# The hull of slope lines: relu chains over diagonal products, lines in SBUF, and three lines on GpSimd

### What does this kernel compute?

```python
def _L3_ffn_ref(x, Wt, bt, sl_cvx, of_cvx, sl_ccv, of_ccv, alpha, Wc, bc, Wg, bg, Wd, bd):
    B, S, D_MODEL, FFN, P = (8, 2048, 128, 512, 8)
    ...
    s = jax.nn.sigmoid(alpha)
    def blk_fn(xx):
        t = jnp.max(xx[:, None, :] + Wt[None, :, :], axis=-1) + bt
        z = t[:, :, None]
        cvx = jnp.max(z * sl_cvx[None] + of_cvx[None], axis=-1)
        ccv = jnp.min(z * sl_ccv[None] + of_ccv[None], axis=-1)
        return s * cvx + (1.0 - s) * ccv
    trop = jax.lax.map(blk_fn, xb).reshape(T, FFN)
    classical = jax.nn.gelu(xf @ Wc + bc, approximate=False)
    g = jax.nn.sigmoid(xf @ Wg + bg)
    fused = g * trop + (1.0 - g) * classical
    out = fused @ Wd + bd
```

### What was edited?

Line 0 to 4 of the convex side are no longer made one by one from the second unit on. With the slopes' differences on the diagonal of 128x128 matrices, TensorE multiplies the tile into PSUM, ScalarE takes a relu of it with the difference of the offsets as its bias, TensorE adds the next diagonal product, and so on, four relus and five products for five lines. Lines 5 to 7 of that side are GpSimd's, in rings in SBUF. The concave side's first line is a diagonal product in PSUM too, and its other seven are ScalarE's, in a ring of four lines in SBUF. The states now lie in PSUM, and only the last step of a side writes `hull`. The first unit still has 14 steps. GpSimd builds the 24 diagonals earlier, while VectorE adds four small table steps, and one `d` of tile 1 moves from ScalarE's chain to VectorE. The merge of `pool_max` moves from the second unit to the first.

```diff
@@ -312,7 +312,7 @@
         G = arena_gates[2:4] + mask_gates[2:4]
         hull = lay(2, 2, HALF, to=0)
 
-        F1_ACT = 118
+        F1_ACT = 117
         BASE_ACT = 1
         KP = 51
         CHAINS = ((0, 0, D), (1, 0, F1_ACT))
@@ -337,7 +337,47 @@
         c_ps = sem("c_ps"); c_read = sem("c_read");
         chain_ps = sem("chain_ps"); chain_act = sem("chain_act")
         row_of_x = sem("row_of_x"); max_step = sem("max_step"); merged = sem("merged")
-        line_ps = sem("line_ps"); line_used = sem("line_used"); base_ready = sem("base_ready"); rest_ready = sem("rest_ready"); 
+        rest_ready = sem("rest_ready"); diag_ready = sem("diag_ready")
+        base_ready = sem("base_ready"); base_ps = sem("base_ps"); line_made = sem("line_made"); pool_line = sem("pool_line")
+        hull_step = sem("hull_step"); hchain_ps = sem("hchain_ps"); hchain_act = sem("hchain_act")
+        CHAINED = 5
+        step_slope = W["b0"][:, 0:FT * (CHAINED + 1)].rearrange("p (f k) -> p f k", f=FT)
+        step_offs = W["b0"][:, FT * (CHAINED + 1):FT * 2 * CHAINED].rearrange("p (f k) -> p f k", f=FT)
+        HU = 2 * FT
+        FIRST_OPS = [(0, p) for p in range(1, 5)] + [(1, 1)] + [(0, p) for p in range(5, PP)] + [(1, p) for p in range(2, PP)]
+        UNIT_OPS = [(0, CHAINED), (0, CHAINED + 1), (1, 1), (0, CHAINED + 2)] + [(1, p) for p in range(2, PP)]
+        hull_ops = [(u, side, p) for u in range(HU) for side, p in (UNIT_OPS if u else FIRST_OPS)]
+        act_lines = [o for o in hull_ops if o[1] or not o[0]]
+        pool_lines = [o for o in hull_ops if not o[1] and o[0]]
+        STEP = {o: i + 1 for i, o in enumerate(hull_ops)}
+        SIDE_DONE = {(u, side): STEP[u, side, PP - 1] for u in range(HU) for side in range(2)}
+        CHAIN_ORDER = [(1, 0), (1, 1), (1, 2), (2, 0), (1, 3), (2, 1), (1, 4)]
+        RELU_ORDER = [(1, 0), (1, 1), (1, 2), (2, 0), (1, 3), (2, 1)]
+        for u in range(1, HU):
+            CHAIN_ORDER += [c for c in ((u + 1, 2), (u + 2, 0), (u + 1, 3), (u + 2, 1), (u + 1, 4)) if c[0] < HU]
+            RELU_ORDER += [c for c in ((u + 1, 2), (u + 2, 0), (u + 1, 3), (u + 2, 1)) if c[0] < HU]
+        CHAIN_AT = {c: i + 1 for i, c in enumerate(CHAIN_ORDER)}
+        RELU_AT = {c: i + 1 for i, c in enumerate(RELU_ORDER)}
+        LR = 4
+        line_ring = [W["w1e"][:, 0:HALF], W["w1e"][:, HALF:N], arena[:, 6 * HALF:7 * HALF],
+                     emptied[:, :, :].rearrange("p b c -> p (b c)")[:, 0:HALF]]
+        xn_flat = xn[:, :, :].rearrange("p t d -> p (t d)")
+        pool_ring = [[res[:, HALF:N], pool_max[:, 0:HALF], pool_max[:, HALF:N]], [xn_flat[:, 0:HALF], xn_flat[:, HALF:N], res[:, 0:HALF]]]
+        diag_homes = ([W["w1m"][:, k * P:(k + 1) * P] for k in range(4)] + [W["w2m"][:, k, :] for k in range(4)] +
+                      [W["win"][:, k * P:(k + 1) * P] for k in range(5)] + [W["woutT"][:, k * P:(k + 1) * P] for k in range(2)] +
+                      [W[w][:, 0:P] for w in ("W0T", "W1n", "W2n", "wlin", "wqT", "wkT", "WVu", "vbias", "blin")])
+        def diag(f, k):
+            return diag_homes[f * (CHAINED + 1) + k]
+        def hull_unit(u):
+            return u // 2, slice(u % 2 * HALF, (u % 2 + 1) * HALF)
+        def upper_state(u):
+            return ps[:, 2 * (u % 2):2 * (u % 2) + 2, :].rearrange("p b n -> p (b n)")
+        lower_state = ps[:, 4:6, :].rearrange("p b n -> p (b n)")
         fuse_step = sem("fuse_step"); fused_ready = sem("fused_ready")
         bd_added = sem("bd_added"); f_ps = sem("f_ps"); x_summed = sem("x_summed")
 
@@ -466,6 +506,16 @@
                 pool.partition_all_reduce(a["S"], a["smax"], P, bass.bass_isa.ReduceOp.max).then_inc(a["S_ready"], 1)
             max_over_tokens(A1)
             max_over_tokens(A3)
+            def diagonals():
+                pool.wait_ge(lines_table, 8)
+                pool.wait_ge(x_ready, 6)
+                for f in range(FT):
+                    for k in range(CHAINED + 1):
+                        i = pool.tensor_scalar(diag(f, k), ident[:], step_slope[:, f, k:k + 1], None, ALU.mult)
+                i.then_inc(diag_ready, 1)
+            diagonals()
 
             def tropical():
 
@@ -501,31 +551,32 @@
                     i.then_inc(fuse_step, 1)
                     pool.wait_ge(fuse_step, fused)
 
-                def base(u):
-
-                    f, cols = u // 2, slice(u % 2 * HALF, (u % 2 + 1) * HALF)
-                    for side in range(2):
-                        pool.tensor_scalar(hull[:, u % 2, side, :], acc[:, f, cols], slope[:, side, f, 0:1], offs[:, side, f, 0:1],
-                                           ALU.mult, ALU.add).then_inc(base_ready, 1)
+                def lines(u):
+                    f, cols = hull_unit(u)
+                    if u == 1:
+                        pool.wait_ge(chain_act, CHAIN_STEPS - 2)
+                    else:
+                        pool.wait_ge(merged, 4)
+                    if u >= 3:
+                        pool.wait_ge(hull_step, SIDE_DONE[u - 2, 0])
+                    for k, p in enumerate(range(CHAINED, PP)):
+                        pool.tensor_scalar(pool_ring[u % 2][k], acc[:, f, cols], slope[:, 0, f, p:p + 1], offs[:, 0, f, p:p + 1],
+                                           ALU.mult, ALU.add).then_inc(pool_line, 1)
                 pool.wait_ge(lines_table, 4)
-                pool.wait_ge(base_ready, 2)
-                pool.wait_ge(chain_ps, CHAIN_STEPS)
-                pool.wait_ge(max_step, DVE_STEPS)
-                pool.wait_ge(chain_act, CHAIN_STEPS - 2)
-                base(1)
-                for u in range(2 * FT - 1):
-                    f, cols = u // 2, slice(u % 2 * HALF, (u % 2 + 1) * HALF)
+                lines(1)
+                lines(2)
+                for u in range(HU - 1):
+                    f, cols = hull_unit(u)
                     t = hull[:, u % 2, 0, :]
                     pool.wait_ge(c_read, 2 * FT + u + 1)
-                    pool.wait_ge(line_used, 2 * (PP - 1) * (u + 1))
+                    pool.wait_ge(hull_step, max(SIDE_DONE[u, 0], SIDE_DONE[u, 1]))
                     then(pool.tensor_tensor(t, t, hull[:, u % 2, 1, :], ALU.add))
                     then(pool.tensor_tensor(t, t, CL[f][:, cols], ALU.subtract))
                     then(pool.tensor_tensor(t, t, G[f][:, cols], ALU.mult))
                     pool.tensor_tensor(acc[:, f, cols], t, CL[f][:, cols], ALU.add).then_inc(fused_ready, 1)
-                    if u >= BASE_ACT - 2 and u + 2 < 2 * FT:
-                        pool.wait_ge(fused_ready, u + 1)
-                        pool.wait_ge(merged, 4 if u + 2 >= 2 * (FT - 1) else 2)
-                        base(u + 2)
+                    if u + 3 < HU:
+                        lines(u + 3)
                 f, cols = FT - 1, slice(HALF, N)
                 pool.wait_ge(c_read, 4 * FT)
                 pool.wait_ge(fused_ready, 2 * FT - 1)
@@ -1046,11 +1097,57 @@
                                start=True, stop=True, skip_group_check=True)
                     m.then_inc(f_ps, 1)
                 pe.wait_ge(max_step, DVE_STEPS)
-                for u in range(2 * FT):
+                pe.wait_ge(chain_act, CHAIN_STEPS - 2)
+                pe.wait_ge(diag_ready, 1)
+                def line(out, u, k, start):
+                    f, cols = hull_unit(u)
+                    for b in range(2):
+                        m = mm(out[:, b * BLK:(b + 1) * BLK], diag(f, k), acc[:, f, cols][:, b * BLK:(b + 1) * BLK],
+                               start=start, stop=True, skip_group_check=True)
+                    return m
+                def base(u):
+                    if u:
+                        pe.wait_ge(hull_step, SIDE_DONE[u - 1, 1])
+                    if u >= HU - 2:
+                        pe.wait_ge(merged, 4)
+                    line(lower_state, u, CHAINED, True).then_inc(base_ps, 1)
+                def upper(u, k):
+                    if u >= HU:
+                        return
+                    if k:
+                        pe.wait_ge(hchain_act, RELU_AT[u, k - 1])
+                    else:
+                        if u >= 2:
+                            pe.wait_ge(hull_step, SIDE_DONE[u - 2, 0])
+                        if u >= HU - 2:
+                            pe.wait_ge(merged, 4)
+                    line(upper_state(u), u, k, k == 0).then_inc(hchain_ps, 1)
+                base(0)
+                pe.wait_ge(merged, 2)
+                upper(1, 0)
+                upper(1, 1)
+                upper(1, 2)
+                upper(2, 0)
+                gate(0)
+                upper(1, 3)
+                upper(2, 1)
+                upper(1, 4)
+                for u in range(1, HU):
+                    base(u)
+                    upper(u + 1, 2)
                     gate(u)
-                    if u:
-                        down(u - 1)
-                down(2 * FT - 1)
+                    upper(u + 2, 0)
+                    upper(u + 1, 3)
```

(157 more changed lines are left out.)

### What did one profiled run look like?

One profiled execution on the slowest core, in us unless ns is written; L12 is line 12 of the kernel. 1 busy time (PEld: TensorE's weight loads), 2 busy tenths in 40 slices (PEclk: granted clock), 3 DMA queues, 4 the chain that ended last, 5 costly groups with the idle time before them and its releaser, 6 DMA issues.

```text
span 1560.1 us, 17984 instructions
## 1 busy us (share of the span) xinstructions
PE 1250.1 (80%) x6565; PEld 684.1 (44%) x6565; DVE 1258.2 (81%) x2307; ACT 1031.9 (66%) x1246; POOL 649.9 (42%) x235
## 2 busy tenths in 40 slices
PE   2998998888899979999899777778777799872343
PEld 2555556778677747776445411112111122211223
DVE  4765666889633385678888799999999999998998
ACT  2044335766333333443654699999999999999996
POOL 0000650000000000000000099999999999997675
PEclk9997999999899999999999899999999999995555
DMA  6800000000000000000000242222322222310000
GB/s 246 311 8 14 1 1 28 1 1 1 1 1 1 1 1 1 1 1 1 1 1 1 76 169 103 108 91 99 108 108 108 105 88 105 108 54 1 0 0 28
DMA packets 20176, 81.20 MB, mean 52 GB/s; under 512 B 5372, under 2 KB 9348, under 8 KB 11140
## 3 DMA queue, kind: packets, MB, share of 16 engines
q1 hardware_dynamic: 19510, 75.85, 13.6%
q10 hardware_dynamic: 576, 4.19, 0.7%
HBM read 76.47 MB, written 1.47 MB: 50 GB/s over the span
## 4 chain that ended last, share of the span: by engine, by line
PE 35%; DVE 31%; issue 18%; ACT 12%; DMA 2%; POOL 1%; ACTq 0%; DVEq 0%; POOLq 0%; SPq 0%
DVE mask L1927 15%; ACT ps L1320 7%; PE ps L752 6%; PE ps L794 4%; PE ps L873 4%; PE ps L775 4%; PE ps L864 3%; PE ps L667 2%; DVE xn L1570 1%; PE ps L573 1%; ACT xn L1182 1%; DVE XT L1574 1%; DMA arena<-in_adjT 1%; PE ps L950 1%; DVE stats L1346 1%
## 5 line engine op out<-in xcount | busy, mean ns | idle before, releaser
L1927 DVE SCALAR_TENSOR_TENSOR mask<-ps,w_Wt,mask 128x1024 f32<-128x1024 f32 x424 | 505.8, 1273 | 1.5 <-PE ps L950 1.5
L1286 ACT ACTIVATE ps<-ps,wstep 128x1024 f32<-128x1024 f32 x488 | 497.5, 1109 | 11.2 <-PE ps L950 8.1
L950 PE MATMUL ps<-arena,seld 96*128 96x512 bf16 x976 | 293.4, 386 | 78.1 <-ACT ps L1286 74.2
L493 POOL TENSOR_SCALAR arena<-arena,w_Wt 128x2048 f32<-128x2048 f32 x50 | 271.6, 5433 | 4.9
L466 POOL PARTITION_ALL_REDUCE arena<-arena x2 | 0.7, 372 | 518.6 <-DVE arena L1517 518.6
L752 PE MATMUL ps<-arena,xn 128*128 128x195 bf16 (+1 forms) x768 | 187.5, 278 | 29.3 <-DVE XT L1574 21.4
L950 PEld LDWEIGHTS ps<-arena,seld 96*128 96x128 bf16 x976 | 65.2, 98 | 279.2 <-ACT ps L1286 253.1
L950 PE MATMUL ps<-arena,selx 96*128 96x512 bf16 x544 | 164.8, 387 | 27.9 <-DVE mask L1927 25.2
L1182 ACT ACTIVATE xn<-arena 128x1024 bf16<-128x1024 f32 (+1 forms) x128 | 118.6, 933 | 60.4 <-PE ps L752 60.1
L752 PE MATMUL ps<-arena,XT 128*128 128x195 bf16 (+1 forms) x640 | 157.3, 286 | 0.0
L1967 DVE TENSOR_TENSOR arena<-arena,ps 128x1024 f32<-128x1024 f32 x112 | 128.2, 1216 | 7.1 <-ACT ps L1320 6.9
(11 more groups left out here) (351 smaller groups left out, 2200.6 us busy)
## 6 DMA issues: line engine op xcount, KB each, us to landing
mask<-dif_dram SPq DMA_DIRECT2D x25, 1024.0 KB, 4.7
xn<-dif_dram SPq DMA_DIRECT2D x13, 1024.0 KB, 4.6
arena<-dif_dram SPq DMA_DIRECT2D x13, 1024.0 KB, 4.6
arena<-in_adjT SPq DMA_DIRECT2D x12, 1024.0 KB, 8.7
arena<-in_adjT ACTq DMA_DIRECT2D x4, 1024.0 KB, 9.4
arena<-arena SPq DMA_DIRECT2D x12, 128.0 KB, 2.5
w_w1e<-in_w1e SPq DMA_DIRECT2D x1, 1024.0 KB
arena<-in_w2e SPq DMA_DIRECT2D x1, 1024.0 KB, 4.9
```

The costliest lines, as they stand in the source:

```text
L493: pool.tensor_scalar(pool_max, pool_max, W["Wt"][:, 3, D - KP + k + 1:D - KP + k + 2], None, ALU.max).then_inc(pool_step_d, 1)
L950: m = mm(ps[:, bank + b, :], sel.broadcast_to([3 * GF, P]), xg[:, g, c * BLK:(c + 1) * BLK], start=start, stop=True, skip_group_check=True)
L1286: A(state, state, ACT.Relu, bias=wstep[:, f, d + 1:d + 2]).then_inc(chain_act, 1)
L1927: V.scalar_tensor_tensor(dst, src, w, dst, ALU.add, ALU.max).then_inc(max_step, 1)
```

### How fast was the old version?

| what | value |
| --- | --- |
| time, median of 3 runs | 1562.51 us (1561.74 to 1563.91) |
| profiled execution, its own time | 1561.92 us |
| span of the profile | 1560.1 us |
| busy: TensorE, VectorE, ScalarE, GpSimd | 1250.1, 1258.2, 1031.9, 649.9 us |
| chain that ended last, from 1370 us on, by line | L1320 (ScalarE's lines) 55.3%, issue 9.6%, L1927 7.6% |

### Faster or slower?

The kernel now needs 1.3% less time.

The changed kernel took 1542.2 us (median of 4 runs, 1539.6 to 1549.1) against 1562.99 us before: a ratio of 0.9874, 95% interval 0.9838 to 0.9911. A second set of runs of the same two kernels gave 1546.6 against 1559.8 us, ratio 0.9909 (0.9889 to 0.9929).

A forecast was written before the change was run, and what follows sets the result against it. TensorE was to bound five units at about 16.2 us. Five units gain 1.0 us each, two gain 3.7 each, the first loses 2: about 10 us off, 1552 us, range 1539 to 1567 us.

The forecast's parts named there:

- the first step of the prediction: Hull, per unit before the change: VectorE 17.2 us and ScalarE 17.1 us, both full, so both must shrink.
- The clock: Hull, TensorE: busy without a gap, so clock 1.00 instead of 0.64; a 128x512 f32 product 0.98 us, not 1.88.
- The danger named beside it: Hull: waits for relus leave gaps, clock near 0.6, units up to 30 us, about 1625 us; slower given 0.18.
- TensorE's price and what bounds a unit: Hull: seven product pairs and eight small products, 15.7 us, 16.2 with waits; TensorE bounds five units.
- The last two units: End of hull: fewer chain steps, so VectorE's 13.5 us bounds each; a gain of 3.7 us each.
- The start: First unit of the hull: some 3 us gained, since two lines are made before the merge.
- The first units: Start of hull: first unit loses some 5 us to relus between its lines; the next gains 1.0 us.

### Why was the prediction right about the direction, near on the units for a wrong reason, and low on the gain?

The forecast was 1552 us, about 10 us off; measured were 1542.2 us against 1563.0, and 1546.6 against 1559.8 in a second set. Counted in the traces from the first step of the maximum, which leaves out an earlier start that moves by up to 7 us from run to run, the change is worth 16.6 us.

**The main cause.** In the hull, the last stage, VectorE and ScalarE were both full (busy 49.9 and 49.2 of the 50 us from 1450 to 1500) at 17.2 us a unit of 128 x 1024 values, and the change takes work off both: VectorE goes from 14 extremes, the maxima and minima with a line, to ten, because TensorE and ScalarE fold five convex lines into a relu chain, and ScalarE loses three lines to GpSimd. Units then take 15.46 us, and 13.0 of the 16.6 us come from the six units between the first sum and the seventh. Both reliefs are needed. With the chain taken out and GpSimd's lines kept, VectorE was full again, units took 17.55 us or more and the kernel 1561.6 us, a ratio of 1.0003 to before. With the chain kept and GpSimd's lines made by ScalarE, ScalarE was full, units took 16.45 us and the kernel 1557.8 us, a ratio of 0.9986. Both kept the earlier start of the hull, some 3.4 us, so behind it neither gained. That both engines were full was the first step of the prediction, and it held.

**The clock.** Foreseen was a full clock, since TensorE would be busy nearly throughout. It was 1.00 over 1450 to 1500 us, against 0.57 in the same window before; not so at the ends of the hull, with 0.59 over 1400 to 1404 us, 0.69 over 1412 to 1416, 0.62 over 1525 to 1530 and 0.50 over 1530 to 1535. The danger named beside it, gaps at the relus that bring the clock down, is real: with three more lines on ScalarE the clock fell to 0.50 in a late unit, which then took 19.3 us. In the kernel as changed the clock was 1.00 there.

**TensorE's price and what bounds a unit.** This step failed in its mechanism. The prediction charged 0.98 us for an f32 product of 512 columns, 15.7 us a unit, and made TensorE the bound at 16.2 us. That price was busy time over count, and the records of neighbouring products overlap: in the trace after, a pair is recorded with 1.88 us and the next one starts 1.72 us after it, 0.86 us a product, and the down projection takes 1.8 us, so the sum is 7 x 1.72 + 1.8 = 13.8 us. What set 15.46 us was a ring: VectorE's sum of a projected unit into x and four extremes, 6.2 us, then four pairs of chain products, 7.4 us, and the projection, 1.8 us, on TensorE, for which the next sum waits. Putting the sum behind the first two extremes takes the projection out of the ring; with the same products the unit fell to 13.92 us, VectorE's own time, and the kernel from 1546.6 to 1538.6 us. That the forecast of 16.2 us came near the measured 15.46 was luck. The Trainium skill, Trainium Kernel Development and Optimization, section Performance Expectations, calls matmul busy time a bad metric for how close a kernel is to roofline, because matmuls are pipelined. The trace shows such an overlap in the price of a product: 0.98 us by busy time against 0.86 us from start to start.

**The last two units.** Forecast were 13.5 us each, measured 14.45 and 13.92. The second is VectorE's own time, with no wait for another engine; the first has 0.45 us of waiting for the projection. The forecast priced VectorE's 11 steps at 1.22 us each, but consecutive steps of the lower side start 1.33 us apart. Over the six units the forecast came to 4 x 1.0 + 2 x 3.7 = 11.4 us of gain, and 13.0 were measured.

**The start.** Forecast was a gain of 3 us, measured 3.6: the merge comes 1.5 us earlier because one step of the maximum moved from ScalarE's chain to VectorE, which had waited 3.68 us for that chain, and the first extreme follows 2.1 us sooner because ScalarE makes one result, not three, between the merge and it. Both reasons are read from the timelines; neither was tried alone.

**The first units.** This is the term that was most mis-sized, 4.1 of the 6.2 us that the forecast lacked. The prediction took 5 us for the relus that ScalarE makes between the lines of the first unit, and gave the second 1 us of gain, so the two together would have been 4 us longer. They took 37.2 us from the first extreme to the first sum, against 37.3. Taken singly, the first unit lasted 20.4 us with the merge of GpSimd's tile, 2.4 us, now in it, against 18.2, and the second 16.8 against 19.1 with that merge in it: less the merge, the relus cost the first unit nothing, and the second, with four extremes fewer, gained nothing, since VectorE waited 4.0 us in it. VectorE waited for ScalarE in the first unit before, too: 2.21 us, behind the sigmoid and its table load in the midst of the lines. Now the sigmoid comes after the unit's lines, four lines can lie ready in the ring, and the merge of GpSimd's tile stands in this unit and gives ScalarE time. That these three are what paid for the relus is read from the two timelines and was not tried one by one.

### What carries over to other kernels?

When two engines are full in the same stage, take steps off both in one change: counted from the first maximum step, relieving ScalarE alone cost 1 us here and VectorE alone gained 3, which was the earlier start; both together gained 16.6. Price a pipelined engine by the distance between the starts of its instructions, not by busy time over count. When afterwards every engine has gaps and the step is still constant, follow the chain once around the ring and move the link that has slack: one sum moved by two instructions was worth 7.8 us.

### What did the runs show of the hardware that was not expected?

A VectorE step that needs the step just before it costs more than its own work. In the changed kernel the lower side's extremes, each on the state that the one before wrote, start 1.33 to 1.34 us apart; where the two sides alternate, as in most of the kernel without the relu chain, they start 1.13 us apart, at the same recorded length of 1.22 to 1.23 us. The end of a unit of that kernel has both, a step behind one of the other side, 1.13 us after it, and a step behind one of its own side, 1.32 us after it:

```profile
1478.62 1.22 DVE L2079 TENSOR_TENSOR arena<-ps,arena 128x1024 f32<-128x1024 f32 x1
1479.75 1.23 DVE L2079 TENSOR_TENSOR ps<-ps,w_w1e 128x1024 f32<-128x1024 f32 x1
1481.07 1.23 DVE L2079 TENSOR_TENSOR arena<-ps,arena 128x1024 f32<-128x1024 f32 x1
```

The Trainium skill, VectorE: DVE Perf Modes, section The DRAIN you can't avoid, has eight copies take 13.88 us with a semaphore after each and with one after the last alone, so that the semaphore cost nothing extra there. Here every step sets a semaphore in both cases, and waiting for the step just before costs 0.2 us more than waiting for an older one; no run here shows a step without its semaphore.

The two levels of the clock can be read off one instruction: a pair of f32 products of 512 columns took 1.88 us of busy time at 1.00 and 3.78 us at 0.50, the latter in the kernel with GpSimd's lines on ScalarE.
